# Sums of squares with the squares as the standing operand, and a norm's root on 16 columns

**Trace summary.** How to read it: one execution, slowest core, us unless ns; L and a number is a source line. 1 busy time by engine, 2 the same in 40 slices (tenths; PEclk the granted TensorE clock), 3 DMA queues, 4 the chain that set the end, 5 groups by cost and what they waited for, 6 DMA issues and landing times.

```text
span 1458.3 us, 21958 instructions; the slowest of 8 cores (1456.0 to 1458.3 us)
## 1 busy us (share of the span) xinstructions
PE 1432.4 (98%) x7852; PEld 701.9 (48%) x7852; DVE 755.4 (52%) x1332; ACT 512.2 (35%) x592; POOL 152.9 (10%) x380
## 2 busy tenths in 40 slices
PE   6999999999999999999999999999999999999998
PEld 4545555544554454455554444555444444444443
DVE  6664568655466764457765455675323323323324
ACT  2465355354445454355444534542210010010010
POOL 1452011111001111111011111100000000000000
PEclk7999999999999999999999999999999999999999
DMA  9842888697869868978699788863354454454451
GB/s 220 266 116 29 127 132 129 100 152 112 133 101 148 138 103 125 136 123 140 101 143 144 118 121 131 126 114 91 83 120 109 112 126 108 105 134 105 107 121 58
DMA packets 56131, 179.00 MB, mean 123 GB/s; under 512 B 6356, under 2 KB 14932, under 8 KB 51800
## 3 DMA queue, kind: packets, MB, share of 16 engines
q0 software_dynamic: 29952, 109.07, 50.6%
q1 hardware_dynamic: 25784, 68.25, 16.4%
q10 hardware_dynamic: 288, 0.28, 0.1%
HBM read 261.45 MB, written 25.17 MB: 197 GB/s over the span
## 4 chain that ended last, share of the span: by engine, by line
PE 92%; DVE 3%; DMA 1%; issue 1%; ACT 1%; POOL 0%; DVEq 0%; SPq 0%; POOLq 0%; ACTq 0%
PE pP L471 72%; PE pP L468 14%; DVE kv_f L550 1%; PE pTR L356 1%; DMA pieces_sb<-wv 1%; PE pO L391 1%; PE pSC L375 1%; PE pKV L367 1%; PE pO L389 1%; PE pP L403 1%; DVE sT L563 1%; ACT xnT L743 0%; DVE pieces_sb L590 0%; DMA xtile<-x 0%; PE pO L346 0%
## 5 line engine op out<-in xcount | busy, mean ns | idle before, releaser
L471 PE MATMUL pP<-xnT,wsl 128*128 128x512 bf16 x4096 | 913.1, 379 | 0.0
L471 PEld LDWEIGHTS pP<-xnT,wsl 128*128 128x128 bf16 x4096 | 394.9, 98 | 448.0
L831 ACT ACTIVATE pieces_sb<-pieces_sb 128x2048 bf16<-128x2048 bf16 x128 | 243.6, 1903 | 1.2 <-DMA pieces_sb<-pn 1.1
L471 PE MATMUL pP<-O_sb,wsl 128*128 128x512 bf16 x1024 | 223.5, 379 | 0.0
L694 DVE TENSOR_TENSOR s<-pP,rsq_rep 128x512 f32<-128x512 f32 x64 | 44.3, 691 | 267.8 <-PE pP L471 267.8
L792 ACT ACTIVATE g_t<-pP,biasW 128x512 bf16<-128x512 f32 x64 | 44.0, 688 | 367.0 <-PE pP L471 367.0
L468 PE MATMUL pP<-wsl,xnT 128*128 128x512 bf16 x768 | 168.2, 379 | 0.0
L471 PEld LDWEIGHTS pP<-O_sb,wsl 128*128 128x128 bf16 x1024 | 100.1, 98 | 121.0
L550 DVE SCALAR_TENSOR_TENSOR kv_f<-kv_f,bd,pKV 128x128 f32<-128x128 f32 x224 | 77.6, 347 | 83.6 <-PE pKV L367 65.3
L468 PEld LDWEIGHTS pP<-wsl,xnT 128*128 128x128 bf16 x768 | 74.6, 98 | 87.8
L590 DVE TENSOR_TENSOR pieces_sb<-pieces_sb 128x2048 bf16<-128x2048 bf16 x64 | 78.0, 1219 | 29.6 <-ACT pieces_sb L831 29.5
(11 more groups left out here) (94 smaller groups left out, 955.2 us busy)
## 6 DMA issues: line engine op xcount, KB each, us to landing
pieces_sb<-pn POOLq DMA_DIRECT2D x128, 512.0 KB, 7.7
wsl<-wproj POOLq DMA_DIRECT2D x48, 512.0 KB, 9.8
xtile<-x SPq DMA_DIRECT2D x16, 1024.0 KB, 9.2
xT_fc<-xT SPq DMA_DIRECT2D x16, 1024.0 KB, 8.3
outT<-outb SPq DMA_DIRECT2D x64, 256.0 KB, 3.6
wffn_scr<-wst SPq DMA_DIRECT2D x64, 128.0 KB, 5.4
wsl<-wffn_scr SPq DMA_DIRECT2D x16, 512.0 KB, 8.9
wsl<-wout POOLq DMA_DIRECT2D x16, 512.0 KB, 5.6
```

The lines of the kernel that those rows point to most:

```text
L471: i = e.matmul(pP[G % 3][:], wsl[w % NW][:, c * 128:(c + 1) * 128], rhs[:, c * T + b * 512:c * T + (b + 1) * 512], start=(c == 0), stop=(c ...
L831: e.activation(out=half, in_=half, func=AF.Tanh, scale=0.5).then_inc(a_pn, 1)
```

**Old kernel.**

| | before |
|---|---|
| time, median of 3 runs | 1459.26 us (1459.23 to 1459.26) |
| profiled execution: its time | 1459.83 us |
| profiled execution: span of the slowest core | 1458.3 us |
| spans of the 8 cores | 1456.0 to 1458.3 us |
| TensorE (PE) busy | 1432.4 us, 98% |
| VectorE (DVE) busy | 755.4 us, 52% |
| ScalarE (ACT) busy | 512.2 us, 35% |
| chain that ended last | PE 92%, DVE 3%, DMA 1%, issue 1%, ACT 1% |
| granted TensorE clock, mean of the slowest core | 0.992 |

**Task.**

```python
xn = layernorm(x)                                    # x: (8, 2048, 2048)
# lightning attention, 16 heads of 128, linear recurrence
qkv = silu(xn @ w_qkv.T); q, k, v = split(qkv)       # per head
out = o_inter + o_intra                              # blocks with decay, (n, 2048)
var = mean(out * out, axis=-1)                       # over all 16 heads of a token
out = norm_w * (out * rsqrt(var + 1e-6))
s = (sigmoid(xn @ w_gate.T) * out) @ w_out.T
# ffn, weights soft-quantized from pweight and nweight
g = silu(xn @ weight.T + bias)
return x + s * g
```

**Patch.** The squares `sq4[c]` become the standing operand, in four blocks of 128 tokens, and one column of ones moves: each sum of squares is four matmuls with one moving column, whose result is one column of `pSS`, tokens on partitions. `pSS` then holds 128x16 sums, each once, and the root is taken on 128x16. One transfer stores the 2048 values element by element in the order of the tokens; the broadcast to `rsq_rep` stays. The first sum also waits for the evictions of the transposes that had used the bank.

```diff
-    ones_w = sb(es, "ones_w", (128, 224), BF16)
+    ones_w = sb(es, "ones_w", (128, 2), BF16)
...
-    rv = sb(esD, "rv", (128, 512), F32)
-    ry = sb(esD, "ry", (128, 512), F32)
-    rt = sb(esD, "rt", (128, 512), F32)
+    rv = sb(esD, "rv", (128, NTT), F32)
+    ry = sb(esD, "ry", (128, NTT), F32)
+    rt = sb(esD, "rt", (128, NTT), F32)
...
-    def ones_at(g):
-        return ones_w[:, 96 - 32 * g:224 - 32 * g]
...
                 e.wait_ge(v_sqa, sums_done(h, c))
-                e.matmul(pSS[:], ones_at(c), sq4[c][:], start=(h == 3 and c == 0),
-                         stop=(h == NH - 1 and c == 3)).then_inc(pe_ss, 1)
+                if h == 3 and c == 0:
+                    e.wait_ge(a_xev, 2 * NTT)
+                for i in range(4):
+                    j = 4 * c + i
+                    r = e.matmul(pSS[:, j:j + 1], sq4[c][:, i * 128:(i + 1) * 128], ones_w[:, 0:1],
+                                 start=(h == 3 and j == 0), stop=(h == NH - 1 and j == NTT - 1))
+                r.then_inc(pe_ss, 1)
...
-        mark(e.memset(ones_w[:], 0.0))
-        settle()
-        e.memset(ones_w[:, 96:128], 1.0)
+        e.memset(ones_w[:], 1.0)
...
-                    e.tensor_scalar(out=ry[:], in0=pSS[:], scalar1=1.0 / D, scalar2=1e-6,
+                    e.tensor_scalar(out=ry[:], in0=pSS[:, 0:NTT], scalar1=1.0 / D, scalar2=1e-6,
                                     op0=ALU.mult, op1=ALU.add).then_inc(v_ry, 1)
...
         e.wait_ge(v_rsq, 1)
-        for g in range(NTG):
-            e.dma_start(out=rsq_dram[:, g * 512:(g + 1) * 512],
-                        in_=rv[32 * g:32 * g + 1, :]).then_inc(d_rs, 16)
-        e.wait_ge(d_rs, 16 * NTG)
+        e.dma_start(out=rsq_dram.rearrange("o (j p) -> p (o j)", p=128), in_=rv[:],
+                    allow_slow_non_contiguous=True).then_inc(d_rs, 16)
+        e.wait_ge(d_rs, 16)
         e.dma_start(out=rsq_rep[:], in_=rsq_dram.broadcast_to([128, T])).then_inc(d_rb, 16)
```

**Predicted.** The prediction took TensorE to bound the kernel: +0.4 us for the 16 sums, nothing for the root and the store within its 18 us of slack, giving 1459.6 us, range 1458.2 to 1462.3.

**Outcome.** The edit hardly moved the run time (+0.38%).

| | before | changed |
|---|---|---|
| time | 1459.1 to 1460.0 us | 1464.86 to 1465.19 us |
| ratio to before | | 1.0038, 95% interval 1.0024 to 1.0051 |
| span of the slowest core, profiled | 1458.3 us | 1463.3 us |
| PE busy | 1432.4 us | 1429.6 us |
| chain that ended last | PE 92%, DMA 1% | PE 88%, DMA 5% |

The changed kernel is slower by 0.38%, some 5.5 us (1459.4 x 1.0038 = 1464.9 us).

The account below looks back on a forecast made before the run.

Parts of the forecast that it names:

- TensorE bounds the stretch: Around the sums of squares, TensorE was taken as the limit: 92% of the chain that ended last, projections back to back.
- a delayed norm costs nothing until its banks are full: At the norm's first use, TensorE was to stand only after three banks of projections, near 10 us.
- The slack of 18 us for the store: Between root and first multiply: 3 us, about 5 us saved by the root and near 10 us of projections.
- the three banks' 10 us: After the norm's first use is due: three banks of projections, near 10 us, that TensorE can run before it stands.
- the 3 us up to the first multiply: From the broadcast's landing to the first multiply needing it, held by TensorE, not the data: 3 us of slack.
- the store's price: Store of 2048 elements of 4 bytes after the root: priced by no row, expected within 18 us, costing nothing.
- the chance of 0.11 for slower: Slower by over 0.2%, chance 0.11; strongest way: one-column matmuls wait for whole loads, 440 ns per sum, +3.5 us.
- The sums' term: TensorE's sums of squares: four loads, 220 ns against 0.22 us; some 25 ns more per sum allowed, +0.4 us over 16.
- 55 ns for a weight load: In TensorE's sums: pace of one 128x128 load, read from eight 128-column matmuls that start 0.44 us apart in all.
- at most 1.5 us: In TensorE's sums: the most that a load cheaper than 55 ns would give back.
- The root on 16 columns: Vector operations shrink from 512 columns to 16, norm ready about 5 us earlier; with the store in slack, no gain or cost.

**Why the prediction was wrong.**

The main cause of the measured outcome: the store of 2048 neighbouring 4-byte elements completed only after 19.5 us and delayed the norm so far that TensorE stood 5.0 us and then ran 16 matmuls slower, for the most part at half the clock, 2.3 us more. Less the 1.9 us that the new sums gave back, these make 5.4 of the 5.5 us measured. With the store written in 128-byte rows and all else kept, the kernel took 0.9988 of the time before; with the element store it took 1.0038.

- That TensorE bounds the stretch, and that a delayed norm costs nothing until its banks are full, was right. The slack of 18 us for the store came near the truth by luck. By the trace the store may take about 17 us if the broadcast takes its old 6.0 us: the store went out at 1021.85, and the broadcast had to land 5 us before it did, by 1044.8. But I added the three banks' 10 us to the 3 us up to the first multiply, and those 3 us run while TensorE fills the first bank. In the trace before, the banks would have been full at 1047.7, and the multiply must start 0.8 us before that, so that the broadcast, which landed at 1037.9, could have come 9.0 us later. The root saved 5.5 us where I had about 5, and I left out the 2.4 us from the old store's issue to the broadcast's. 9.0 + 5.5 + 2.4 is the 17 us again.
- The step that failed is the store's price. I wrote that no row prices single elements, and then that I expected the store to stay within the slack of 18 us. It took 19.5 us, 2.6 more than it could, and the broadcast 8.3 us, 2.3 more than before. Those two make the stand of 4.96 us. No row carried that expectation, so the chance of 0.11 for slower, built on TensorE alone, left out the real way to slower.
- The broadcast took longer in the wake of the same store: with the store in rows of 64 bytes it took 4.4 to 6.0 us over the cores, as before the change, with the elements 64 bytes apart 5.1 to 8.1 us, and with them side by side 7.7 to 14.1 us. In part it shared the engines: on the slowest core a 512 KB weight load on another queue was issued at 1035.84, moved nothing until the store completed at 1041, and then ran beside the broadcast. That is not all of it. On the whole, the sooner a core's store completed, the longer its broadcast took, up to 14.1 us behind a store of 14.3 us, with 14 GB/s in the stretch after the broadcast's issue; both together took 26.4 to 28.4 us on every core. So something beyond the core's own completion held the transfers up. All eight cores store at about the same time, and no run has one core store alone, so whether they hold each other up stays open. The Trainium skill (DMA: Bandwidth & Descriptors, Back-pressure in remote DMA) says that stalled writes hold up the other queues of the same engine as well, for another kind of transfer, between the SBUFs of two cores. The weight load that did not move fits it, but no run here shows where the writes waited.
- The clock after a stand was missing from the sum. The granted clock fell to 0.50 while TensorE stood, and 16 matmuls took 5.96 us for 3.62: 2.3 us beside the 4.96 us. The stand cost 7.3 us in all. On the one core whose stand was only 3.60 us the same 16 matmuls took 3.61 us, and that core's span grew by 2.2 us (1456.7 to 1458.9), while the span of the one described here grew by 5.1 us (1458.2 to 1463.3).
- The sums' term had the right form and the wrong size. I took 55 ns for a weight load from matmuls of 128 columns that carried one each. With one moving column a load and its matmul took 25 ns, a sum 0.10 us for 0.22; so the 55 ns were not the load's. I forecast +0.4 us for the 16 sums, and "at most 1.5 us" back; they gave 1.9 us back. The Trainium skill (TensorE: Matmul & The Clock Gate, Weight-path perf modes) has full 128-column bf16 weights loaded by a faster path, measured at about twice the speed; the 25 ns don't contradict it, and no run here compares the paths.
- The root on 16 columns was to bring nothing to the time. Where the store goes out in rows that holds: the gain there (0.9988) is that of the sums. In the changed kernel the norm was ready 7.6 us earlier by the clock (1021.85 for 1029.43), of which 2.1 us are the lead of the sums, and the store used up the rest. By an estimate from these times, TensorE would have stood some 5.5 us longer with the old root.
- Neither the number nor the size of the elements explains the 19.5 us. The same 2048 elements landed in 4.2 to 6.8 us when 64 bytes apart, on a chip on which they took 17.7 to 22.2 us side by side, and in 6.6 to 10.9 us when 16 bytes apart; a store with only half of them single, and the rest in 32-byte pieces, took 23.3 us. What decides is how closely the separate writes lie in DRAM. The length of the stretch within which they disturb each other, the reason why, and how the 23.3 us came about stay open. The Trainium skill (DMA: Bandwidth & Descriptors, Specifications) has transfers below 512 bytes done by read-modify-write. No run here shows that step, and size alone isn't enough: rows of 64 and of 128 bytes are below it too and landed in 1.4 us.

**What to carry to other kernels.**

Before a result with tokens on partitions is spread through DRAM, turn it so that the pieces written are rows: with a transpose in blocks of 32x32 on VectorE, 0.21 us, the rows were stored and the broadcast was out after 3.1 us, where the store of single elements alone took 19.5 us. A slack is only worth something against a priced transfer; where no row prices it, the way to slower through it belongs among the chances. To read a weight load's cost, look at matmuls with few columns: loads that seemed to cost 55 ns beside 128 columns cost no more than 25 ns beside one.

**What the runs showed of the hardware that was not expected.**

- 2048 4-byte writes side by side in DRAM showed their packets within the first 4 us but completed after 14.3 to 22.2 us, and a load on another queue issued meanwhile did not move. Apart by 64 bytes they completed in 4.2 to 6.8 us.
- On cores where such a store completed early, the 1 MB broadcast behind it took longer, up to 14.1 us for 6.0 before: 26.4 to 28.4 us for both on all eight cores.
- A 128x128 bf16 weight load with a one-column matmul runs at a pace of 25 ns (four in 0.10 us).
- A stand of TensorE of 4.96 us brought the granted clock from 1.00 to 0.50, and it was back at 1.00 by 5.4 us after work resumed. After a stand of 3.60 us on another core, 16 matmuls took 3.61 us, as at full clock.
